# Own programs for the first four passes and for the draining steps of a 32-group pipeline, with W1 loaded ahead of x

## The chip, the cores and the metric

The kernel runs on one core of one Trainium2 chip, in one launch. The metric is the device time in microseconds (us), the median of several executions. The profile comes from one further execution. The engines are PE (matrix products), DVE (vector), ACT (scalar activation), POOL (GpSimd) and SP, which in this kernel only issues transfers. Each engine runs its own stream of instructions in order, and semaphores make one stream wait for another.

## What is computed

There are 128 graphs of 128 nodes with 256 features. `x` is [128, 128, 256], `adj` is [128, 128, 128] and holds edge weights, many of them zero. Two layers follow one another, each with a residual and a normalisation without gain:

```
# layer 1: two hypergraph convolutions
H  = (adj != 0);  w = adj[:, 0, :]
conv(x, W, b) = 1/(H w) * H @ ( 1/(colsum H) * (H^T @ (x @ W^T)) ) + b
h  = layer_norm(relu(conv(x, W1, b1)), gamma, beta)      # 512 hidden
x1 = norm(x + conv(h, W2, b2) + x)
# layer 2: attention with 8 heads of 32
scores = (q @ k^T) * 32**-0.5 * (adj + adj)              # masked by multiplication
y  = softmax(scores) @ v @ Wo^T + bo
out = norm(x1 + y)
```

## The kernel before

Four graphs make a group, so there are 32 groups (`GROUPS`). One group's work is cut into five stages: **front** (transpose the adjacency, form the incidence matrix and its degrees, the propagator `PT`, and `px`, x carried over it), **back** (the hidden product `a0`..`a3` with W1, relu and its statistics, `pr0`..`pr3`, the second product `o20`, `o21` with W2, the first residual and its normalisation to `x1`), **proj** (`xt`, the transposed x1, then q, k, v and the scores `sm`), **attn** (the softmax, the context `c0`..`c3` with the turned exponentials, its transpose `ct`, the output product `y0`, `y1`) and **done** (the last normalisation and the store). All products are split into a high and a low half, so each is three products: hi times hi, hi times lo, lo times hi.

One pass of the program works on five groups at a time, one in each stage: front of n+1, back of n, proj of n-1, attn of n-2 shifted once more (n-3 for done). A hardware loop (`Fori`) runs the full pass 28 times. Ahead of it stand four passes in which the later stages have no group yet (the fill), behind it three in which the early stages have none left (the drain). In the kernel before, fill, loop and drain on each engine are the same function `emit`, with the parts of absent stages left out, and the very last pass is `emit_last`.

The PE writes into four PSUM banks in turn (`RING = 4`). The order of the tiles in `TILES` decides which tile takes which bank, and `claim` makes PE wait until the tile that stands four places ahead in that order has been read. A second area, `scores`, holds one pair of graphs of scores at a time.

POOL subtracts the row maximum (`subtract_max`), and takes the high half from the exponentials (`exponentials_low`, on DVE for the last group). SP turns the high and the low halves with transposing transfers (`turn_high`, `turn_low`), eight for a group, and `context` waits for both halves of its graph. POOL forms `res2` = x1 + bo (`residual2`), which before waits until the previous group's `z2` (output plus residual) has read it. `inverse_root` is POOL's power of -1/2.

In the first pass also the weights are made ready: W1's halves; W2 times gamma, less its column means (`weight_products` on PE, `centred_weights` on DVE); and the halves of the four projection weights (`projection_halves`, `projections_low`).

Of the kernel before, what the change touches and what calls it, by code (L numbers as in the profile page):

```python
# [32 lines left out]
F32 = mybir.dt.float32  # L33
# [19 lines left out]
LAST_TILES = ["c0", "c1", "c2", "c3", "ct0", "ct1", "y0", "y1"]  # L53
# [3 lines left out]
class Section:  # L57

    def __init__(self, front, back, proj, attn, done, first_use, shift, before):
        self.front, self.back, self.proj, self.attn, self.done = front, back, proj, attn, done
        self.first_use, self.shift = first_use, shift
        self.order = list(before)
        for tile in TILES if proj is not None or front is not None else LAST_TILES:
            group = front if tile in FRONT else back if tile in BACK else proj if tile in PROJ else attn
            if group is not None:
                self.order.append((tile, group))  # L70
        self.tiles = [tile for tile, _ in self.order[len(before):]]

    def bank(self, tile):
        return (self.shift + self.tiles.index(tile)) % RING

    def full(self, tile):

        return self.first_use + (self.shift + self.tiles.index(tile)) // RING + 1

    def before(self, tile):  # L80

        at = len(self.order) - len(self.tiles) + self.tiles.index(tile) - RING
        return self.order[at] if at >= 0 else None
# [7 lines left out]
def gnn_kernel(nc, x, adj, w1t, w2t, w_proj, b1, vec_cols, vec_rows, out):  # L91
# [11 lines left out]
    with ctx:  # L103
# [3 lines left out]
        def sem(name):  # L107
# [91 lines left out]
        edge_w_turned, edge_w_step, products_in, products_ready = (  # L199
            sem("edge_w_turned"), sem("edge_w_step"), sem("products_in"), sem("products_ready"))  # L200
# [46 lines left out]
        def sections(eng, emit, emit_last):  # L247

            tiles, last = 0, []

            def section(front, back, proj, attn, done):
                nonlocal tiles, last
                s = Section(front, back, proj, attn, done, tiles // RING, tiles % RING, last)
                tiles, last = tiles + len(s.tiles), s.order[-RING:]
                return s

            emit(section(0, None, None, None, None))
            emit(section(1, 0, None, None, None))
            emit(section(2, 1, 0, None, None))
            emit(section(3, 2, 1, 0, None))  # L260
            steps, uses = GROUPS - 4, len(TILES) // RING
            assert len(TILES) % RING == 0 and [tile for tile, _ in last] == TILES[-RING:]
            with eng.Fori(3, GROUPS - 1) as n:

                last = Section(n, n - 1, n - 2, n - 3, None, 0, 0, []).order[-RING:]
                emit(Section(n + 1, n, n - 1, n - 2, n - 3, (n - 3) * uses + tiles // RING, tiles % RING, last))
            tiles += steps * len(TILES)
            last = Section(GROUPS - 1, GROUPS - 2, GROUPS - 3, GROUPS - 4, None, 0, 0, []).order[-RING:]
            emit(section(None, GROUPS - 1, GROUPS - 2, GROUPS - 3, GROUPS - 4))
            emit(section(None, None, GROUPS - 1, GROUPS - 2, GROUPS - 3))  # L270
            emit_last(section(None, None, None, GROUPS - 1, GROUPS - 2))
# [5 lines left out]
        def _(sp):  # L277
            sp.dma_start(w_nat[0:N, :], adj[:, 0, :]).then_inc(edge_w_loaded, 16)
            sp.dma_start(adj_in[:], adj_g[:, 0:G, :]).then_inc(adj_loaded, 16)
            sp.dma_start(vectors[:], vec_cols).then_inc(vectors_loaded, 16)  # L280
            sp.dma_start(b1_rows[:], b1.rearrange("(a n) -> a n", a=1).partition_broadcast(128)).then_inc(vectors_loaded, 16)
            sp.dma_start(x_in[:], x_g[:, 0:G, :]).then_inc(x_loaded, 16)
            sp.dma_start(w1_in.rearrange("p (t n) -> p t n", t=DT),
                         w1t.rearrange("(t p) n -> p t n", p=128)).then_inc(w1_loaded, 16)
            sp.dma_start(w2_in.rearrange("p (t n) -> p t n", t=HT_),
                         w2t.rearrange("(t p) n -> p t n", p=128)).then_inc(w2_loaded, 16)
# [18 lines left out]
            
            def store(o):
                sp.wait_ge(y_ready, G * o + G)
                sp.dma_start(out_g[:, bass.ds(o * G, G), :], y_out[:]).then_inc(stored, 16)
# [16 lines left out]
            load_x(2)  # L325
            load_adj(3)
            load_x(3)
            turn_high(0, 0)
            load_mask(1)
            turn_low(0, 0)  # L330
            turn_high(0, 1)
            turn_low(0, 1)
            turn_high(0, 2)
            turn_high(0, 3)
            load_adj(4)
            turn_low(0, 2)
            turn_low(0, 3)
            load_x(4)
            with sp.Fori(3, GROUPS - 2) as n:
# [22 lines left out]
            turn_high(GROUPS - 3, 0)  # L362
            load_mask(GROUPS - 2)
            turn_low(GROUPS - 3, 0)
            turn_high(GROUPS - 3, 1)
            turn_low(GROUPS - 3, 1)
            turn_high(GROUPS - 3, 2)
# [5 lines left out]
            load_mask(GROUPS - 1)  # L373
            turn_low(GROUPS - 2, 0)
            turn_high(GROUPS - 2, 1)
            turn_low(GROUPS - 2, 1)
            turn_high(GROUPS - 2, 2)
            turn_high(GROUPS - 2, 3)
            turn_low(GROUPS - 2, 2)
            turn_low(GROUPS - 2, 3)  # L380
            store(GROUPS - 3)
            turn_high(GROUPS - 1, 0)
            turn_low(GROUPS - 1, 0)
            turn_high(GROUPS - 1, 1)
            turn_low(GROUPS - 1, 1)
            store(GROUPS - 2)
# [4 lines left out]
            store(GROUPS - 1)  # L391
            sp.wait_ge(stored, 16 * GROUPS + 16)
# [3 lines left out]
        def _(pe):  # L396
# [42 lines left out]

            def weight_products():  # L440

                pe.wait_ge(products_in, 5)
                pe.wait_ge(edge_w_step, 2)
                mm(prep_bank[0][:], mean_w[:], v_squares, start=True, stop=True)
                for t in range(HT_):
                    mm(prep_bank[1][:, 0:D], mean_w[:], w2_gamma[:, t * D:(t + 1) * D], start=t == 0, stop=t == HT_ - 1)
# [133 lines left out]
            def output(s, j, pair):  # L580
                tile = f"y{pair}"
                bank = claim(s, tile)
                pe.wait_ge(ct_lo, 2 * j + 2)
# [5 lines left out]

            def emit(s):  # L590
                f, b, p, j, o = s.front, s.back, s.proj, s.attn, s.done
                front, back, proj, attn, done = (n is not None for n in (f, b, p, j, o))
                if back:
                    hidden(s, b, 0)
                    hidden(s, b, 1)
                if proj:
                    x1_transposed(s, p, 0)
                    x1_transposed(s, p, 1)
                if back:
                    hidden(s, b, 2)  # L600
                    hidden(s, b, 3)
                if back and not later(b):
                    weight_products()
                if proj:
                    queries_keys(s, p, "q", WQ, 0)
                    queries_keys(s, p, "q", WQ, 1)
                    queries_keys(s, p, "k", WK, 0)
                if front:
                    incidence_transposed(s, f)
                if proj:  # L610
                    queries_keys(s, p, "k", WK, 1)
                if attn:
                    context(s, j, 0)
                if back:
                    propagate_r(s, b, 0)
                    propagate_r(s, b, 1)
                    propagate_r(s, b, 2)
                if proj:
                    score_pair(s, p, 0)
                if back:  # L620
                    propagate_r(s, b, 3)
                if attn:
                    context(s, j, 1)
                if back:
                    second_conv(s, b, 0)
                    second_conv(s, b, 1)
                if attn:
                    context(s, j, 2)
                    context(s, j, 3)
                if front:  # L630
                    shared_edges(s, f, 0)
                    shared_edges(s, f, 1)
                if attn:
                    context_transposed(s, j, 0)
                    context_transposed(s, j, 1)
                if proj:
                    score_pair(s, p, 1)
                if front:
                    propagate_x(s, f, 0)
                if attn:  # L640
                    output(s, j, 0)
                    output(s, j, 1)
                if proj:
                    values(s, p, 0)
                if front:
                    propagate_x(s, f, 1)
# [750 lines left out]
```

## Time and profile before

| | us |
|---|---|
| median of 3 runs | 1269.36 (1269.04 to 1270.93) |
| profiled execution, its own time | 1268.02 |
| its span, first to last instruction | 1265.9 |
| PE busy in the span | 1197.4 (95%) |
| DVE / POOL / ACT busy | 1102.4 / 986.6 / 843.7 |
| granted TensorE clock, mean | 0.975 of full |

Busy time is an average over three stretches with different limits: the fill up to the loop's first hidden product, the loop, and the drain. The granted clock has two levels, 1.0 (2.4 GHz) and 0.5 (1.2 GHz); a value between is a mean over a stretch.

### The profile page before, as it was taken

How to read it: one execution, taken by the hardware profiler on the slowest of the kernel's cores; microseconds unless marked ns; L12 is line 12 of the kernel's file. 1: busy time of each engine (PE TensorE's matmuls, PEld its weight loads, DVE VectorE, ACT ScalarE, POOL GpSimd, SP SyncE). 2: the span in 40 equal slices, each digit the busy share in tenths (PEclk: the TensorE clock that was granted, in tenths of full speed). 3: DMA queues.
4: the chain of work that ended last, by engine and by line, in shares of the span. 5: the costliest groups of instructions: out<-in, count | busy, mean ns of one | idle time of the engine just before them, and what ended most of it. 6: DMA issues, size and time to landing. Idle time of an engine off the chain costs nothing.

```text
span 1265.9 us, 35426 instructions
## 1 busy us (share of the span) xinstructions
PE 1197.4 (95%) x12183; PEld 1084.5 (86%) x12183; DVE 1102.4 (87%) x2652; ACT 843.7 (67%) x1478; POOL 986.6 (78%) x753
## 2 busy tenths in 40 slices
PE   6799999999999999999999999999999999999743
PEld 5689898899998989999898999989899998988742
DVE  5778999999999999999999999999999999998763
ACT  3355768666677776667777666676866667787543
POOL 3558788888888888888888888888888888888550
PEclk9899999999999999999999999999999999999875
DMA  4013554344345434444553344455334435443334
GB/s 136 33 37 74 101 117 100 92 99 98 81 109 116 112 87 99 99 88 94 116 116 87 95 99 99 83 116 116 93 95 100 97 79 116 116 99 71 80 67 92
DMA packets 340360, 120.50 MB, mean 95 GB/s; under 512 B 272624, under 2 KB 339824, under 8 KB 340336
## 3 DMA queue, kind: packets, MB, share of 16 engines
q1 hardware_dynamic: 340336, 120.18, 41.7%
q8 instruction: 15, 0.25, 0.1%
q14 instruction: 9, 0.07, 0.0%
HBM read 36.25 MB, written 16.78 MB: 42 GB/s over the span
## 4 chain that ended last, share of the span: by engine, by line
PE 91%; DVE 2%; POOL 2%; issue 2%; ACT 1%; DMA 1%; SPq 0%; ACTq 0%; POOLq 0%; DVEq 0%
PE ring L433 57%; PE ring L502 9%; PE ring L568 6%; PE scores L557 5%; PE ring L484 5%; PE ring L577 3%; PE ring L522 3%; PE ring L468 2%; PE ring L459 1%; DMA p_nat<-in_w1t 1%; POOL res L1297 1%; POOL res L1290 0%; ACT x L751 0%; DVE mx L1064 0%; DMA p_lo<-p_nat 0%
## 5 line engine op out<-in xcount | busy, mean ns | idle before, releaser
L1315 POOL TENSOR_TENSOR p_nat<-sm,p_nat 128x1024 f16<-128x1024 f32 x124 | 265.7, 2153 | 87.1 <-ACT sm L743 87.1
L1309 POOL TENSOR_TENSOR sm<-sm,mx 128x1024 f32<-128x1024 f32 x128 | 241.4, 1896 | 0.0
L1245 POOL TENSOR_TENSOR z_rstd<-z_var,neg_half 128x2 f32<-128x2 f32 (+1 forms) x96 | 78.5, 817 | 106.5 <-DVE z_var L1005 82.4
L1057 DVE TENSOR_TENSOR sm<-scores,adj_mask 128x1024 f32<-128x1024 f32 x128 | 153.2, 1218 | 7.7 <-PE scores L557 7.7
L1064 DVE TENSOR_REDUCE mx<-sm 128x8 f32<-128x1024 f32 x128 | 155.0, 1212 | 0.0
L735 ACT ACTIVATE p_nat<-sm,p_bias 128x1024 f16<-128x1024 f32 x128 | 147.0, 1148 | 1.6 <-POOL sm L1309 1.6
L743 ACT ACTIVATE sm<-sm,p_bias 128x1024 f32<-128x1024 f32 x128 | 147.2, 1150 | 1.2
L673 ACT ACTIVATE PT<-ring 128x256 f32<-128x256 f32 x64 | 24.0, 383 | 178.9 <-PE ring L468 178.7
L502 PE MATMUL ring<-PTr,r 128*128 128x128 f32 x1024 | 130.2, 280 | 0.0
L673 ACT ACTIVATE v_hi<-ring 128x512 f16<-128x512 f32 x64 | 38.4, 599 | 134.7 <-PE ring L433 134.7
L502 PEld LDWEIGHTS ring<-PTr,r 128*128 128x128 f32 x1024 | 119.2, 192 | 3.8
L568 PE MATMUL ring<-v_hi,p_hi 128*128 128x33 f16 x1024 | 88.6, 179 | 25.7 <-issue 15.2
L568 PEld LDWEIGHTS ring<-v_hi,p_hi 128*128 128x128 f16 x1024 | 79.9, 96 | 36.6 <-issue 35.2
L960 DVE TENSOR_TENSOR pr_lo<-ring,pr_hi 128x512 fp32r<-128x512 f32 x128 | 82.2, 684 | 19.2 <-ACT pr_hi L673 19.2
L953 DVE SCALAR_TENSOR_TENSOR r<-ring,node_scale,b_rows 128x512 f32<-128x512 f32 x128 | 92.4, 741 | 5.9 <-PE ring L433 5.8
L433 PE MATMUL ring<-w_hi,pr_hi 128*128 128x256 f32 x512 | 86.2, 292 | 5.8 <-DVE w_lo L896 5.8
L968 DVE BATCH_NORM_STATS2 r_stats<-r 128x6 f32<-128x512 f32 x128 | 84.7, 684 | 7.3 <-ACT r L703 7.3
L568 PE MATMUL ring<-v_hi,p_lo 128*128 128x33 f16 x1024 | 87.8, 178 | 0.0
L568 PE MATMUL ring<-v_lo,p_hi 128*128 128x33 f16 x1024 | 87.7, 178 | 0.0
L433 PE MATMUL ring<-w_hi,px_hi 128*128 128x512 f32 x256 | 84.8, 412 | 2.9 <-DVE px_lo L960 1.9
L1303 POOL TENSOR_TENSOR res<-x,b_rows 128x1024 f32<-128x1024 f32 x32 | 76.2, 2381 | 13.8 <-DVE z L1015 13.8
L433 PE MATMUL ring<-w_lo,pr_hi 128*128 128x256 f32 x512 | 83.6, 286 | 0.0
(148 smaller groups left out, 3744.2 us busy)
## 6 DMA issues: line engine op xcount, KB each, us to landing
x_in<-in_x SPq DMA_DIRECT2D x32, 512.0 KB, 3.7
out_dram<-y_out SPq DMA_DIRECT2D x32, 512.0 KB, 4.3
adj_in<-in_adj SPq DMA_DIRECT2D x32, 256.0 KB, 3.1
adj_mask<-in_adj SPq DMA_DIRECT2D x32, 256.0 KB, 2.9
p_hi<-p_nat SPq DMA_TRANSPOSE x128, 3.1
p_lo<-p_nat SPq DMA_TRANSPOSE x128, 3.3
p_nat<-in_w_proj SPq DMA_DIRECT2D x1, 1024.0 KB, 10.6
p_nat<-in_w1t SPq DMA_DIRECT2D x1, 512.0 KB, 7.2
```

The lines of the kernel that those rows point to most:

```text
L433: last = mm(dst, a, b, start=(m == 0), stop=(m == len(pairs) - 1))
L502: last = mm(bank[:, t * C:(t + 1) * C], r[:, g, t * C:(t + 1) * C], PTr[:, g, :], start=True, stop=True)
L568: last = mm(bank[:, h * (HD + 1):(h + 1) * (HD + 1)], pT[a][:, g, h % QT * DT + h // QT, :], v[b][:, g, h, :], start=m == 0, stop=m == 2)
L735: nc.scalar.activation(p_nat[:, 0, g, :, :].rearrange("p h c -> p (h c)"), sm[:, g, :, :, :].rearrange("p h t c -> p (h t c)"), ACT.Exp, b ...
L743: nc.scalar.activation(rows, rows, ACT.Exp, bias=p_bias[:]).then_inc(p_all, 1)
L953: V.scalar_tensor_tensor(out=r[:, g, :], in0=bank[:], scalar=node_scale[:, g:g + 1], in1=b1_rows[:], op0=ALU.mult, op1=ALU.add).then_inc(p ...
L960: V.tensor_tensor(halves[1], bank[:], halves[0].bitcast(F32), ALU.subtract).then_inc(lo_sem, 1)
L968: V.bn_stats(r_stats[:, g, :], r[:, g, :]).then_inc(r_stats_ready, 1)
L1057: V.tensor_tensor(sm[:, g, :, :, :], scores[:, :, g % 2, :, :], adj_mask[:, g, :].unsqueeze(1).unsqueeze(1).broadcast_to([128, QT, DT, C]) ...
L1064: V.tensor_reduce(mx[:, g, :, :], sm[:, g, :, :, :], AX.X, ALU.max).then_inc(mx_ready, 1)
L1309: P.tensor_tensor(sm[:, g, :, :, :], sm[:, g, :, :, :], mx[:, g, :, :].unsqueeze(3).broadcast_to([128, QT, DT, C]), ALU.subtract).then_inc ...
L1315: P.tensor_tensor(p_nat[:, 1, g, :, :].rearrange("p h c -> p (h c)"), sm[:, g, :, :, :].rearrange("p h t c -> p (h t c)"), p_nat[:, 0, g, ...
```

## The change

1. The order of the tiles in the fill and in the drain is written out (`FIRST`, 78 entries, and `LAST`, 50), and each engine has a program of its own for both (`emit_first(a, b, c, d)`, `emit_last(a, b, c, d)`), in which stages of different passes may interleave. The full pass in the loop keeps its order and its banks: 78 tiles stand ahead of it, as before.
2. At the start W1 is loaded ahead of x, and both ahead of the small vectors. ACT takes the high half of W1 after the first propagators and no longer ahead of them.
3. W2's column means have a product and a semaphore of their own (`weight_means`, `means_ready`).
4. In the drain the `res2` of the last group but one is written into `x_in`, which is free by then.
5. The last group's tail works on pairs of graphs: `ct` is transposed pair by pair, so that `y0` needs only the first pair; statistics, inverse root, normalisation and store are done for each pair.
6. SP's order of turns, loads and stores in fill and drain is changed.

```
+FIRST = [("ht", 0), ("skip", 0), ("s0", 0), ("s1", 0), ("ht", 1), ("px0", 0), ("px1", 0), ("a0", 0), ("a1", 0),
+         ("a2", 0), ("a3", 0), ("pr0", 0), ("s0", 1), ("s1", 1), ("pr1", 0), ("pr2", 0), ("pr3", 0), ("px0", 1),
+         ("o20", 0), ("o21", 0), ("skip", 1), ("px1", 1), ("a0", 1), ("ht", 2), ("a1", 1), ("a2", 1), ("skip", 2),
...
@@ sync
             sp.dma_start(adj_in[:], adj_g[:, 0:G, :]).then_inc(adj_loaded, 16)
+            sp.dma_start(w1_in ...).then_inc(w1_loaded, 16)
+            sp.dma_start(x_in[:], x_g[:, 0:G, :]).then_inc(x_loaded, 16)
+            sp.dma_start(w2_in ...).then_inc(w2_loaded, 16)
             sp.dma_start(vectors[:], vec_cols).then_inc(vectors_loaded, 16)
...
@@ tensor
+            def weight_means():
+                pe.wait_ge(products_in, HT_)
+                for t in range(HT_):
+                    last = mm(prep_bank[1][:, 0:D], mean_w[:], w2_gamma[:, t * D:(t + 1) * D], start=t == 0, stop=t == HT_ - 1)
+                last.then_inc(means_ready, 1)
...
+            def emit_first(a, b, c, d):
...
+                weight_means()
+                weight_products()
+                propagate_r(b, 0, 0)
+                shared_edges(b, 1, 0)
+                shared_edges(b, 1, 1)
+                propagate_r(b, 0, 1)
+                propagate_r(b, 0, 2)
+                propagate_r(b, 0, 3)
+                propagate_x(b, 1, 0)
+                second_conv(b, 0, 0)
...
+            def emit_last(a, b, c, d):
...
+                x1_transposed(b, GROUPS - 1, 0)
+                x1_transposed(b, GROUPS - 1, 1)
+                output(a, GROUPS - 3, 0)
+                output(a, GROUPS - 3, 1)
+                queries_keys(b, GROUPS - 1, "q", WQ, 0)
...
+                output(c, GROUPS - 1, 0, False)
+                output(c, GROUPS - 1, 1, False)
...
@@ vector, the end of the weights in emit_first
+                hidden_variance(b, 0)
+                row_constants()
+                centred_weights()
+                pr_low(b, 0, 0)
+                node_degrees(b, 1, 0)
+                node_degrees(b, 1, 1)
...
@@ gpsimd
             def residual2(s, j, again):
-                if again:
-                    pool.wait_ge(z2_ready, 2 * j)
+                if last_but_one(j):
+                    pool.wait_ge(px_hi, 2 * GROUPS)
+                    pool.wait_ge(x_doubled, GROUPS)
+                elif again:
+                    pool.wait_ge(z2_ready, 2 * j - 2 if isinstance(j, int) and j == GROUPS - 1 else 2 * j)
```

Three places of the engines' orders are shown, each before and after.

On PE, at the very start. `ring<-ident,adj_in` is the transpose of an adjacency, `ring<-U,HT` the propagator, `ring<-PT,x_in` the product `px`. Before:

```order
L459 MATMUL ring<-ident,adj_in 128x128 [waits adj_loaded]
L459 MATMUL ring<-ident,adj_in 128x128 x3
L468 MATMUL ring<-U,HT 128x130 [waits u_ready,wg_ready]
L468 MATMUL ring<-U,HT 128x130
L484 MATMUL ring<-PT,x_in 128x128 [waits x_loaded,pt_ready]
L484 MATMUL ring<-PT,x_in 128x128 x3
```

After:

```order
L487 MATMUL ring<-U,HT 128x130 [waits u_ready,wg_ready]
L487 MATMUL ring<-U,HT 128x130
L478 MATMUL ring<-ident,adj_in 128x128 [waits adj_loaded,ht_ready]
L478 MATMUL ring<-ident,adj_in 128x128 x3
L503 MATMUL ring<-PT,x_in 128x128 [waits x_loaded,pt_ready]
L503 MATMUL ring<-PT,x_in 128x128 x3
L503 MATMUL ring<-PT,x_in 128x128 [waits x_loaded,pt_ready,node_step]
L503 MATMUL ring<-PT,x_in 128x128 x3
L447 MATMUL ring<-w_hi,px_hi 128x512 [waits w1_ready,px_lo,node_step]
```

The transposes of group 1's adjacency have moved ahead of group 0's `px`, with their wait for the second load of `adj_in`.

On POOL, at the end of the program. `sm<-sm,mx` is `subtract_max`, `p_nat<-sm,p_nat` is `exponentials_low`, `res<-x,b_rows` is `residual2`. Before, from group 30's low halves:

```order
L1315 TENSOR_TENSOR p_nat<-sm,p_nat 128x1024 x2
L1303 TENSOR_TENSOR res<-x,b_rows 128x1024
L1309 TENSOR_TENSOR sm<-sm,mx 128x1024 x3
L1245 TENSOR_TENSOR z_rstd<-z_var,neg_half 128x4
L1264 TENSOR_TENSOR z_shift<-z_neg,z_rstd 128x4
L1309 TENSOR_TENSOR sm<-sm,mx 128x1024
```

After:

```order
L1770 TENSOR_TENSOR p_nat<-sm,p_nat 128x1024 x2
L1689 TENSOR_TENSOR z_rstd<-z_var,neg_half 128x4
L1716 TENSOR_TENSOR z_shift<-z_neg,z_rstd 128x4
L1764 TENSOR_TENSOR sm<-sm,mx 128x1024 x4
L1689 TENSOR_TENSOR z_rstd<-z_var,neg_half 128x4
L1716 TENSOR_TENSOR z_shift<-z_neg,z_rstd 128x4
L1758 TENSOR_TENSOR res<-x,b_rows 128x1024
L1689 TENSOR_TENSOR z_rstd<-z_var,neg_half 128x2
L1709 TENSOR_TENSOR z_shift<-z_neg,z_rstd 128x2
```

The four subtractions of the last group now stand together, ahead of `residual2` and of its wait for `z2`.

On SP, the last turns and stores. Before:

```order
L313 DMA_TRANSPOSE p_hi<-p_nat 128x8x128
L319 DMA_TRANSPOSE p_lo<-p_nat 128x8x128
L313 DMA_TRANSPOSE p_hi<-p_nat 128x8x128
L319 DMA_TRANSPOSE p_lo<-p_nat 128x8x128
L308 DMA out_dram<-y_out 128x4x256
L313 DMA_TRANSPOSE p_hi<-p_nat 128x8x128
```

After:

```order
L332 DMA_TRANSPOSE p_lo<-p_nat 128x8x128 x2
L326 DMA_TRANSPOSE p_hi<-p_nat 128x8x128 x3
L332 DMA_TRANSPOSE p_lo<-p_nat 128x8x128
L326 DMA_TRANSPOSE p_hi<-p_nat 128x8x128
L332 DMA_TRANSPOSE p_lo<-p_nat 128x8x128
L321 DMA out_dram<-y_out 128x4x256
L317 DMA out_dram<-y_out 128x2x256 x2
```

Two low halves now stand ahead of the first high half, and the store of group 30 has moved behind all eight turns of group 31.

## Rows read from the trace of the kernel before

**Rows 1.** The page, span and PE's busy tenths in 40 slices.

```profile
span 1265.9 us, 35426 instructions
...
PE   6799999999999999999999999999999999999743
```

**Rows 2.** Busy time and clock of the fill, the loop and the drain.

```profile
core 0: us, PE busy (x) PEld busy (x) DVE busy (x) ACT busy (x) POOL busy (x), PEclk, DMA share, GB/s
0.00:126.00 126.00, 102.83 (x815) 91.42 (x816) 90.62 (x214) 57.25 (x107) 73.72 (x75) 0.95 0.27 70
126.00:1153.80 1027.80, 1027.35 (x10643) 933.73 (x10642) 945.37 (x2297) 729.92 (x1288) 860.54 (x645) 1.00 0.44 100
1153.80:1265.90 112.10, 67.24 (x730) 59.38 (x728) 66.39 (x143) 56.50 (x83) 52.37 (x35) 0.78 0.40 80
```

**Rows 3.** Timeline of PE: first hidden product of loop and drain.

```profile
126.00 0.63 PE L433 MATMUL ring<-w_hi,px_hi 128*128 128x512 f32 x2
...
1153.79 0.63 PE L433 MATMUL ring<-w_hi,px_hi 128*128 128x512 f32 x2
```

**Rows 4.** The chain that ended last, one pass: start, us, what.

```profile
607.31 7.04 PE ring L433 x30
616.79 2.77 PE ring L502 x24
622.35 5.85 PE ring L433 x48
```

**Rows 5.** Timeline of the fill: start, us, engine, line, operation [idle before].

```profile
9.13 1.80 SPq L295 DMA_DIRECT2D adj_in<-in_adj  x1
...
12.12 2.07 PE L468 MATMUL ring<-U,HT 128*128 128x130 f32 x8 [6.83 <-ACT U L688]
...
13.98 2.62 PE L484 MATMUL ring<-PT,x_in 128*128 128x128 f32 x16
...
17.17 0.70 PE L433 MATMUL ring<-w_hi,px_hi 128*128 128x512 f32 x2 [0.56 <-issue]
...
28.23 0.42 DVE L881 COPY u_rows<-scores 128x256 f32<-128x256 f32 x1 [1.92 <-PE scores L451]
...
33.67 1.41 DVE L891 TENSOR_TENSOR sm<-sm,scores 128x256 f32<-128x256 f32 x4
...
38.03 1.19 PE L433 MATMUL ring<-w_hi,pr_hi 128*128 128x256 f32 x4 [5.82 <-DVE w_lo L896]
```

**Rows 6.** The tile adj_in in the first 40 us, issue to landing.

```profile
DMA to landing us min/median/max: 2.9/4.2/7.9
```

**Rows 7.** Busy time and clock of three short stretches, columns as in rows 2.

```profile
12.00:14.00 2.00, 1.88 (x9) 1.91 (x10) 0.19 (x2) 0.94 (x3) 2.00 (x2) 1.00 1.10 351
...
36.00:38.00 2.00, 0.00 (x0) 0.00 (x1) 1.89 (x2) 0.00 (x0) 2.00 (x3) 0.50 0.00 0
38.00:42.00 4.00, 3.97 (x18) 4.00 (x19) 1.39 (x1) 2.05 (x4) 3.65 (x5) 0.50 0.00 0
```

**Rows 8.** Timeline of PE, groups 1 and 0 in the fill.

```profile
51.90 0.71 PE L433 MATMUL ring<-w_hi,px_hi 128*128 128x512 f32 x2 [1.90 <-DVE px_lo L960]
...
67.07 2.84 PE L502 MATMUL ring<-PTr,r 128*128 128x128 f32 x24
```

**Rows 9.** Timelines of the drain: PE, POOL, SP and ACT.

```profile
1192.69 1.67 PE L522 MATMUL ring<-ident,x 128*128 128x128 f32 x8 [2.74 <-ACT x L751]
...
1203.34 0.19 PE L568 MATMUL ring<-v_hi,p_hi 128*128 128x33 f16 x1
...
1223.75 2.38 POOL L1303 TENSOR_TENSOR res<-x,b_rows 128x1024 f32<-128x1024 f32 x1 [13.29 <-DVE z L1015]
1226.10 5.59 POOL L1309 TENSOR_TENSOR sm<-sm,mx 128x1024 f32<-128x1024 f32 x3
...
1243.11 1.24 SPq L319 DMA_TRANSPOSE p_lo<-p_nat  x1
...
1260.52 2.07 ACT L758 ACTIVATE y_out<-z,z_shift,z_rstd 128x256 f32<-128x256 f32 x4 [9.93 <-POOL z_shift L1264]
```

**Rows 10.** The page's costliest groups: row maximum on DVE.

```profile
L1064 DVE TENSOR_REDUCE mx<-sm 128x8 f32<-128x1024 f32 x128 | 155.0, 1212 | 0.0
```

More of the change, by code:

```diff
@@ L64, in __init__ @@
         self.front, self.back, self.proj, self.attn, self.done = front, back, proj, attn, done
[L65 to L71, printed above, removed]
+        self.order = steady(front, back, proj, attn) if order is None else order
@@ L73, in bank, with place @@
+        self.first_use, self.shift, self.earlier = first_use, shift, before
+    def place(self, tile):
+        group = self.front if tile in FRONT else self.back if tile in BACK else self.proj if tile in PROJ else self.attn
+        return self.order.index((tile, group))
     def bank(self, tile):
-        return (self.shift + self.tiles.index(tile)) % RING
+        return (self.shift + self.place(tile)) % RING
     def full(self, tile):
-        return self.first_use + (self.shift + self.tiles.index(tile)) // RING + 1
+        return self.first_use + (self.shift + self.place(tile)) // RING + 1
@@ L80, in before, with steady @@
     def before(self, tile):
-        at = len(self.order) - len(self.tiles) + self.tiles.index(tile) - RING
-        return self.order[at] if at >= 0 else None
+        at = self.place(tile) - RING
+        return self.order[at] if at >= 0 else self.earlier[at] if self.earlier else None
+def steady(front, back, proj, attn):
+    group = {**{t: front for t in FRONT}, **{t: back for t in BACK}, **{t: proj for t in PROJ}, **{t: attn for t in ATTN}}
+    return [(tile, group[tile]) for tile in TILES]
@@ L86, in later, with last_but_one @@
+def last_but_one(group):
+    return isinstance(group, int) and group == 128 // 4 - 2
 def later(group):
@@ L578, in context_transposed, with context_transposed_pair, output @@
                 last.then_inc(bank_full[s.bank(tile)], 1)
-            def output(s, j, pair):
+            def context_transposed_pair(s, j, pair):
+                tile = f"ct{pair}"
+                bank = claim(s, tile)
+                pe.wait_ge(cx_ready, G * j + 2 * pair + 2)
+                for t in range(DT):
+                    for g in (0, 1):
+                        at = (2 * t + g) * C
+                        last = nc.tensor.transpose(bank[:, at:at + C], cx[:, 2 * pair + g, t * C:(t + 1) * C], ident[:])
+                last.then_inc(bank_full[s.bank(tile)], 1)
+            def output(s, j, pair, whole=True):
                 tile = f"y{pair}"
                 bank = claim(s, tile)
-                pe.wait_ge(ct_lo, 2 * j + 2)
+                pe.wait_ge(ct_lo, 2 * j + 2 if whole else 2 * j + pair + 1)
                 for g in (0, 1):
@@ L602, in emit @@
[L602 to L632, printed above, removed]
```

1061 lines of the change are left out of this document (757 added, 304 removed), and 11 rows, old and new, of tables (FIRST, LAST).

## The prediction

> **What bounds the kernel now.** I read the page first. PE stands at nine tenths or more in every slice but the first two and the last three [rows 1], so the question is what those ends cost. Busy time by stretch gives that [rows 2]: from the loop's first hidden product at 126.00 to that of the first draining pass at 1153.79 [rows 3] PE is busy for 1027.35 of 1027.80 us at full clock. That is 28 passes of 36.7 us, bound by PE. The change leaves this pass as it is, so I take nothing from it and add nothing.
>
> The other two stretches are 126.0 and 112.1 us long, with 102.8 and 67.2 us of PE work at a mean clock of 0.95 and 0.78 [rows 2]. The clock makes some of that work longer than it need be. So the whole that could be given back is under 70 us, and what counts is which wait ends last in each stretch. For PE's unit costs I use the chain through one pass of the loop [rows 4]: 30 products of 512 columns, five tiles of a0 or q0 kind, take 7.04 us, so 1.4 for a tile; three pr tiles take 2.77, 0.92 each; the 48 products of the second convolution take 5.85, so a tile of 12 such products (v or y) takes 1.46. For the small pieces (a transposed tile 0.45, a score pair 1.1, a context tile 0.6) I use estimates from the rest of a pass: 36.7 less the large pieces leaves about 13 for 19 of them.
>
> **The fill, step by step.** *The first hidden product gets later.* Before, the propagator's products start at 12.12, after 6.83 us of idle PE, px at 13.98 and the hidden product at 17.17 [rows 5], so px to hidden is 3.2. The new order frees ACT of W1's copy ahead of the propagators, which would let px start near 10. But in PE's queue the transposes of group 1's adjacency now stand ahead of px, and they wait for the second load of adj_in. That load is issued at 9.13, behind all the weights [rows 5], and lands 7.9 us later, at 17.0 [rows 6]. The bytes ahead of it are the same in the new order, so I keep 17.0. Queued behind the wait are px, hence ACT's and DVE's halves of it, hence the hidden product. With 0.5 for the transposes, px starts at 17.5 and the hidden product at about 20.5, which is 3.3 later than before.
>
> *W2 comes out at about the same time.* Hidden 5.6 (to 26.1); the weight products took 28.2 - 17.2 - 5.7 = 5.3 [rows 5] and are not less work when cut in two (31.4); the row constants, four DVE instructions between 0.15 and 0.7, 1.8 (33.2), and they still stand ahead of the centring, so its own early semaphore buys nothing here; centring to the low half 38.03 - 33.67 = 4.4 [rows 5] (37.6). Before it was 38.0.
>
> *What the gate now holds.* By the ring, pr2 claims pr0's bank, and pr_low of pr0 stands behind the centring on DVE. So PE has pr0, the two propagator tiles and pr1 to do until about 34, idles for 4, and then does pr2, pr3 and px before the second convolution, at about 41 against 38.03. On the other side the propagators and px of group 1 are then done, which before came behind it. Before, the clock was at 0.50 in 36 to 42 after the idle time [rows 7]; I count the same loss here, 2.2: half of those 4 busy us, and a little beyond. Second convolution to 49.1, px1 to 50.1: the hidden product of group 1 starts at 50.1 instead of 51.90 [rows 8]. From there to pr of group 1: hidden 5.6, transposes 0.9 and 0.4, q and k 5.6, so 62.6 against 67.07 [rows 8], since the wait for x1 now lies under other work. To the loop it is one pass (36.7) and a pass without the context and its followers (17.4) at PE's pace, 54.1; before it was 126.0 - 67.07 = 58.9, with waits. I add 0.8 for waits I don't see. The loop starts at 117.5: **the fill gives 8.5.**
>
> **The drain.** I count from its start at 1153.8. Before, x1 of the last group is transposed at 38.9, its q and k are done at 49.5 (1203.34), and its first subtract_max runs at 72.3 (1226.10), because POOL's queue has residual2 ahead of it, which waited 13.29 us for z2 of group 30, and the scores' second pair stands behind the context on PE [rows 9]. The last low half is turned at 89.3 (1243.11) and the end is 22.8 behind that.
>
> After: up to x1's transpose PE has four hidden tiles 5.6, xt 0.9, q and k 5.6, four contexts 2.4, two score pairs 2.2, pr 3.7, the convolution 5.85, v 2.9, ct 1.0: 30.2, with 1.5 of waits 31.7. x1's chain behind the convolution (residual, statistics, POOL's root, ACT) is no longer queued behind the output product's work and ends at about 31.3. Output product 2.9 and q, k 5.6, with 0.9 of waits for v and xt halves: q and k end at 41.1, 8.4 earlier. Then score pair 1.1, two masks and one row maximum at 1.2 each (1212 ns [rows 10]; a mask costs the same to within the need): subtract_max of group 31 starts at 46.6, **25.7 earlier**. It writes over sm and needs nothing of z2, and residual2, moved behind it, is due only at the output product. DVE decides what follows: masks, maxima, contexts of group 30 and four exponentials_low share its queue, and the last maximum ends at 55.3, so subtract_max ends at 57.2, the exponentials at 59.7, the last low half at 61.3. SP is late next: both high halves are queued behind the low half of graph 1 (57.1), a turn takes 1.24 to issue [rows 9] and about 1.35 with its gap, so the sixth behind it starts at 65.2 and not at 61.4. From the first subtract to the last turn it is 18.6 against 17.0 before: 24.1 earlier.
>
> The tail of 22.8 shortens by pairs: one pair's transposes less (1.0), y0 started under the second pair's halves (1.0), two of four statistics and aggregations (1.0), a root of two columns (0.3), half of the 2.07 of the normalisation [rows 9] (1.0), 4.3 in all. Normalising and storing group 30 now stands ahead of group 31's pair, and comes out about equal. So the end is at 65.2 + 18.5 = 83.7; with 1.8 of slip 85.5: **the drain gives 26.6.** Its cover: if PE is at half clock in y30 and in the contexts, that hides behind the turns; without the turns it would cost some 3.
>
> **Nothing for the rest.** The pair stores, the changed load order of x and adj for groups 3 and 4 (adj of group 4 is issued at the loop's start and lands in 2.9 to 4.2 us [rows 6]; its transpose stands behind nine tiles, 10.7 us of PE) and the turns' order for groups 0, 29 and 30 are hidden by PE's work; if one is not, it costs 1 to 3.
>
> **A rule against the trace.** After the idle 6.83 us at the start the clock was 1.00 at once [rows 5, 7], so I price the new first wait of 8 us without a slow clock. The Trainium skill, "TensorE: Matmul & The Clock Gate", Part 1 (The HAM clock gate), says that half rate is the default state and only activity lifts it. By that rule the first hidden products run slow and the result would be about 2 us more. The trace disagrees with it at the start and agrees at 36 to 42.
>
> **The sum.** 1268.0 (the profiled execution's own time) - 8.5 - 26.6 = 1232.9; the median of the runs is 1.3 above that execution, so 1234.
>
> **Rivals.**
> - *The fill gives nothing*: the later hidden product (3.3) is carried through, and one more slow stretch (2.2) and waits for px_low and x1 eat the rest. For it: both first gates are unchanged or later. Against: the waits after 67 that go. 1234 + 8.5 = 1242.5. Chance 0.18.
> - *The clock falls in the new first wait*: before, 5.8 idle us ended at 0.50, and 4 us at that level [rows 7] cost 2.2. 1236. Chance 0.12.
> - *adj_in lands sooner*, because W1 and x go first and the small broadcasts later: hidden at 17.2 and all behind it 3 earlier, 1231. Chance 0.08.
> - *The drain is bound by DVE and SP more than I see*, each late exponential passing on 1 to 2 us: ten in sum, 1244. Chance 0.09.
> - *Slower*: the loop is entered with the engines at other distances, and settles at a longer pass, POOL or DVE late at each claim. Each 0.1 us a pass costs 2.8; it decides at 35.1 / 28 = 1.25 us a pass, and gives for example 1276 at 1.5. Against it: PE is busy 1027.35 of 1027.80 while DVE and POOL have 82 and 167 us free [rows 2]. Chance 0.02.
> - *The change does nothing*: the end is set by PE's total and waits only change place, 1269. PE's idle 45 us in the drain speak against it [rows 2]. Chance 0.02.
>
> My forecast, 1226 to 1240 with its own small errors, has 0.49. The range 1222 to 1248 takes in the fill without gain, the sooner load and part of the bound drain, and leaves out under 2 in 10. What a measurement can tell from no change is about 0.2%, or 2.5 us. Faster 0.95, within 0.03, slower 0.02.
>
> **What the new profile should show.** The first px at about 17.5, released by adj_in's load, and the first hidden product near 20.5; a wait of some 4 us on PE ahead of pr2; the loop's first hidden product at 114 to 121; a pass of 36.7; POOL's four subtractions together, 46 to 47 us into the drain; SP's turns of group 31 back to back; 84 to 88 us from the drain's start to the end. The prediction is wrong if the drain's chain runs through a queue that I have as hidden, or if the loop's pass changes.

## The result and the profile after

| | before | after |
|---|---|---|
| median of 4 runs, same chip, us | 1270.14 (1269.04 to 1271.7) | 1235.22 (1233.88 to 1239.68) |
| profiled execution, its own time | 1268.02 | 1234.01 |
| its span | 1265.9 | 1231.6 |
| granted TensorE clock, mean | 0.975 | 0.990 |

The ratio is 0.973, 95% interval 0.9702 to 0.9759: 34.9 us less. The forecast was 1234, in a range of 1222 to 1248.

The page of the changed kernel, its span and PE's busy tenths:

```profile
span 1231.6 us, 35435 instructions
...
PE   5899999999999999999999999999999999999985
```

Busy time of its three stretches, cut at the first hidden products of the loop and of the drain:

```profile
core 0: us, PE busy (x) PEld busy (x) DVE busy (x) ACT busy (x) POOL busy (x), PEclk, DMA share, GB/s
0.00:116.78 116.78, 99.89 (x815) 90.01 (x816) 89.95 (x214) 56.34 (x107) 73.73 (x75) 0.99 0.29 74
116.78:1144.51 1027.73, 1027.32 (x10642) 933.73 (x10641) 945.61 (x2297) 730.30 (x1288) 861.29 (x645) 1.00 0.44 100
1144.51:1231.60 87.09, 65.89 (x730) 58.67 (x728) 66.54 (x145) 56.56 (x83) 52.29 (x37) 0.88 0.57 104
```

Against [rows 2], the fill went from 126.00 to 116.78 (9.2 less, forecast 8.5), the loop from 1027.80 to 1027.73 (forecast: nothing), the drain from 112.10 to 87.09 (25.0 less, forecast 26.6). PE's busy time fell by 3 in the fill and by 1.4 in the drain, while the mean clock rose from 0.95 to 0.99 and from 0.78 to 0.88. The rest, 6.3 and 23.7 us, is waiting that went.

The timeline of its fill, in the rows that answer to [rows 3, 5, 8]. Here and in the timelines below, rows between those shown are left out.

```profile
7.84 1.18 SPq L303 DMA_DIRECT2D adj_in<-in_adj  x1
7.88 2.07 PE L487 MATMUL ring<-U,HT 128*128 128x130 f32 x8 [2.61 <-ACT U L825]
16.02 1.09 PE L478 MATMUL ring<-ident,adj_in 128*128 128x128 f32 x4 [6.07 <-DMA adj_in<-in_adj]
16.90 3.57 PE L503 MATMUL ring<-PT,x_in 128*128 128x128 f32 x16
20.27 0.71 PE L447 MATMUL ring<-w_hi,px_hi 128*128 128x512 f32 x2
...
35.43 1.59 DVE L1150 TENSOR_TENSOR w_lo<-sm,w_hi 128x1024 fp32r<-128x1024 f32 x1
37.67 3.52 PE L521 MATMUL ring<-PTr,r 128*128 128x128 f32 x16 [3.69 <-DVE pr_lo L1214]
48.43 0.72 PE L447 MATMUL ring<-w_hi,px_hi 128*128 128x512 f32 x2
64.86 3.34 PE L521 MATMUL ring<-PTr,r 128*128 128x128 f32 x25
```

The first two waits are those of the prediction: `px` stands behind the transposes, which wait 6.07 us for `adj_in`, and 3.69 us of idle PE stand ahead of `pr2`. Both are new places; the waits that they replace were 6.83 and 5.82 [rows 5], and 2.61 of the first still stands ahead of the propagators.

The drain, in rows that answer to [rows 9]:

```profile
1175.88 1.03 PE L541 MATMUL ring<-ident,x 128*128 128x128 f32 x8
1191.22 5.76 POOL L1764 TENSOR_TENSOR sm<-sm,mx 128x1024 f32<-128x1024 f32 x3 [0.30 <-DVE mx L1319]
1200.35 1.90 POOL L1764 TENSOR_TENSOR sm<-sm,mx 128x1024 f32<-128x1024 f32 x1 [3.37 <-DVE mx L1319]
1200.79 2.54 DVE L1294 TENSOR_TENSOR p_nat<-sm,p_nat 128x1024 f16<-128x1024 f32 x1
1206.19 1.21 DVE L1294 TENSOR_TENSOR p_nat<-sm,p_nat 128x1024 f16<-128x1024 f32 x1
1216.50 2.35 POOL L1758 TENSOR_TENSOR res<-x,b_rows 128x1024 f32<-128x1024 f32 x1
```

`residual2` (L1758) no longer stands ahead of the subtractions, and its own wait has no follower: the output product comes later.

SP's turns of the last group, from the same timeline:

```profile
1198.90 5.75 SPq L332 DMA_TRANSPOSE p_lo<-p_nat  x2
1204.76 4.03 SPq L326 DMA_TRANSPOSE p_hi<-p_nat  x3
1208.90 2.25 SPq L332 DMA_TRANSPOSE p_lo<-p_nat  x1
1211.25 1.25 SPq L326 DMA_TRANSPOSE p_hi<-p_nat  x1
1212.61 1.27 SPq L332 DMA_TRANSPOSE p_lo<-p_nat  x1
```

The first row holds two turns and some 3 us of waiting between them, for the low half of graph 1, which DVE finishes at 1203.33. Six more are queued behind it, back to back.

### The profile page after: what moved, and what is told of

Same layout as the page of the kernel before. It is cut to its first block, busy times and chain, and to the rows that moved or that the text cites. A ratio compares the mean times of both kernels' runs of the same rounds, so it can differ in the third digit from the quotient of the medians.

```text
span 1231.6 us, 35435 instructions
## 1 busy us (share of the span) xinstructions
PE 1193.1 (97%) x12183; PEld 1082.4 (88%) x12183; DVE 1102.1 (89%) x2654; ACT 843.2 (68%) x1478; POOL 987.3 (80%) x755
## 4 chain that ended last, share of the span: by engine, by line
PE 94%; DVE 2%; ACT 2%; issue 1%; DMA 1%; SPq 1%; POOL 0%; ACTq 0%; POOLq 0%; DVEq 0%
PE ring L447 58%; PE ring L521 10%; PE ring L587 6%; PE scores L576 6%; PE ring L503 5%; PE ring L596 2%; PE ring L541 2%; PE ring L487 2%; PE ring L478 1%; DMA adj_in<-in_adj 1%; DVE p_nat L1294 0%; ACT p_nat L872 0%; ACT k L859 0%; ACT r L840 0%; ACT q L859 0%
## 5 line engine op out<-in xcount | busy, mean ns | idle before, releaser
L587 PEld LDWEIGHTS ring<-v_hi,p_hi 128*128 128x128 f16 x1024 | 79.7, 96 | 20.5 <-issue 19.1
L840 ACT ACTIVATE r<-r 128x512 f32<-128x512 f32 x128 | 76.9, 626 | 8.3 <-DVE r L1207 8.3
```

What stands on the lines that cost most here:

```text
L587: last = mm(bank[:, h * (HD + 1):(h + 1) * (HD + 1)], pT[a][:, g, h % QT * DT + h // QT, :], v[b][:, g, h, :], start=m == 0, stop=m == 2)
```

## The experiments

All ran beside the kernel before on the same chip; its medians there were 1268.4 to 1268.7. I compare medians of 4 runs each. The changed kernel's 1235.22 was measured where the kernel before took 1270.14, so a difference of an experiment from it is good to 1 or 2 us and not better; e6, which differs from it in one place that has no effect, gave 1235.19 beside e7, e8 and e9.

**The halves of the change alone.** `e1_fill_only` has the old drain, `e2_drain_only` the old fill:

```
 e1: def emit_last(a, b, c, d):        e2: def emit_first(a, b, c, d):
-        ... the new program           -        ... the new program
+        emit_old(a)                   +        for s in (a, b, c, d):
+        emit_old(b)                   +            emit_old(s)
+        emit_last_old(c)
 (and SP's order and the tiles' table of that end as before)
```

> The changed kernel with the drain of before: PE, ACT, DVE, POOL and SP run the old order behind the loop, with the old wait of residual2 and without pairs. Theory (fill and drain give back separately, at 9.2 and 25.0 us in the profile): the loop's first hidden product at about 116.8, the drain 112 us long, a median near 1260. Rival (the drain's length depends on how the loop was entered, or the fill's gain is lost by the end): the drain is not within 1 us of 112, or the time is at 1268 or more.

> The changed kernel with the fill of before: old start loads, old orders and old turns in the first four passes. The column means keep their own semaphore, which gates nothing here. Theory: the loop's first hidden product at about 126, the drain 87 us, a median near 1244.5. Rival as for the run with the new fill alone: the sum of both parts is off from the whole by more than 2 us.

Measured: 1261.01 (ratio 0.9943, 0.9926 to 0.9959) and 1243.60 (0.9811, 0.9795 to 0.9827), so 7.6 and 25.0 us. In the profiles e1 enters the loop at 118.44, 1.7 later than the changed kernel with the same fill, and its drain takes 112.7; e2 enters at 124.64, 1.4 sooner than the kernel before with the same orders, and its drain takes 86.8. Both drains have the length that they had in the two main profiles to within 0.7, so they don't hang on how the loop was entered. A start of the loop, though, differs by 1.4 to 1.7 between profiles of the same orders. The sum of the two gains is 32.5; the whole gave 34.9 in its own comparison and its twin e6, below, 33.2. The two ends add to within 1 to 2.5 us, which the medians of kernels on different chips don't settle, and three quarters of the gain is the drain's.

**The first wait of the fill.** Two ways of taking it away. `e3_adj_sooner` issues group 1's adjacency ahead of the four projection weights:

```
@@ sync
+            sp.wait_ge(ht_ready, 1)
+            sp.dma_start(adj_in[:], adj_g[:, G:2 * G, :]).then_inc(adj_loaded, 16)
             sp.dma_start(proj_in ...
...
-            load_adj(1)
```

> The changed kernel, with the second load of adj_in issued ahead of the load of the four projection weights, nothing else. Theory (the first px waits on PE behind the transposes that wait for this load, and everything up to the second convolution hangs on it): the load lands near 11, the first hidden product is released by W1's low half near 14 in place of 20.3, the loop starts 5 to 6 us earlier, median 1229 to 1230. Rival (a second gate behind it, the projection weights' squares or the row constants, takes the gain): under 2 us.

`e4_ht_later` puts the transposes behind the first hidden product (and DVE's incidence behind the hidden variance, ACT's edge weights behind the scaled propagator; the table `FIRST` follows, and DVE gets a wait for the small vectors ahead of the pre-activation):

```
@@ tensor, emit_first
-                incidence_transposed(b, 1)
                 propagate_x(a, 0, 0)
...
                 hidden(b, 0, 3)
+                incidence_transposed(b, 1)
                 weight_means()
```

> The changed kernel, with the transposes of group 1's adjacency on PE moved from ahead of px to behind the hidden product of group 0, and the matching steps on DVE and ACT moved with them; the load itself stays last. Theory (the position in PE's queue, not the load, is what costs): first hidden product near 14, loop start 5 to 6 us earlier as with the sooner load, median 1229 to 1230. Rival (the steps moved to DVE's and ACT's busy stretch ahead of the centring cost as much as the gate): under 2 us, though the first hidden product is early.

Measured: 1230.5 (0.9706, 0.969 to 0.9723) and 1228.4 (0.9687, 0.9671 to 0.9703). PE in the fill of `e3_adj_sooner`:

```profile
11.48 1.09 PE L479 MATMUL ring<-ident,adj_in 128*128 128x128 f32 x4 [1.57 <-DMA adj_in<-in_adj]
12.36 3.60 PE L504 MATMUL ring<-PT,x_in 128*128 128x128 f32 x16
15.74 0.74 PE L448 MATMUL ring<-w_hi,px_hi 128*128 128x512 f32 x2
```

and of `e4_ht_later`:

```profile
9.63 2.44 PE L503 MATMUL ring<-PT,x_in 128*128 128x128 f32 x16
13.79 0.71 PE L447 MATMUL ring<-w_hi,px_hi 128*128 128x512 f32 x2 [1.71 <-POOL w_lo L1657]
...
31.62 3.44 PE L521 MATMUL ring<-PTr,r 128*128 128x128 f32 x16 [3.69 <-DVE pr_lo L1214]
```

The first hidden product comes 4.5 and 6.5 us sooner, the loop starts 4.6 and 6.2 sooner (112.18 and 110.57), and the medians are 4.7 and 6.8 lower than the changed kernel's. So a microsecond at the first hidden product is here a microsecond of the whole: the gate at `pr2` moves with it, with the same 3.69 ahead in both. In e4 the wait for the load is gone and the next late thing is POOL's low half of W1. In e3 the product came at 15.74 and not near 14 as expected, since the transposes and the sixteen `px` products ahead of it still take their 4.3 us behind the load, and the time is 0.5 above the expected range.

**The means' own product.** `e6_means_joined` puts the means back behind the other weight products, with the same semaphore:

```
 def weight_products():
...
+                for t in range(HT_):
+                    last = mm(prep_bank[1][:, 0:D], mean_w[:], w2_gamma[...], ...)
+                last.then_inc(means_ready, 1)
...
-                weight_means()
                 weight_products()
```

> The changed kernel, with the column means' products put back between the squares and beta's products, behind both waits, so that nothing uses their early end. Theory (the row constants stand ahead of the centring on DVE and wait for the last product anyway): the low half of W2 comes out at the same time within 0.3 us and the median stays at the changed kernel's within its noise. Rival (the own product brings something): 2 us or more slower.

Measured: 1235.19 (0.9742, 0.9726 to 0.9758), the changed kernel's time, and PE's row at `pr2` in it:

```profile
37.48 3.48 PE L524 MATMUL ring<-PTr,r 128*128 128x128 f32 x16 [3.69 <-DVE pr_lo L1216]
```

**Centring first.** `e9_centre_and_halves` uses that early semaphore: DVE centres W2 ahead of the row constants, and ACT halves the projections behind `pr_high`:

```
@@ vector                              @@ scalar
-                row_constants()       -                projection_halves()
                 centred_weights()                      pr_high(b, 0, 1)
                 pr_low(b, 0, 0)                        pr_high(b, 0, 2)
+                row_constants()                        pr_high(b, 0, 3)
                                       +                projection_halves()
```

> The changed kernel, with the row constants on DVE behind the centring and the first low half of pr, and ACT's projection halves behind the four high halves of pr. Theory (the row constants, waiting for the last weight product, hold the centring and with it pr2's bank; 3.7 us of idle PE and a stretch at half clock follow): the low half of W2 3 to 4 us sooner, no wait over 1 us ahead of pr2, the second convolution's start 3 us sooner, median 3 to 5 us lower. Rival (the projections' halves, now later, are waited for at q and k or delay the first residual on DVE by as much): under 1 us.

Measured: 1238.01 (0.976, 0.9744 to 0.9776), 2.8 slower than the changed kernel, so this theory fell. Its timeline on PE and DVE:

```profile
30.97 2.63 DVE L1148 CAST w_hi<-sm 128x1024 fp32r<-128x1024 f32 x1
35.52 1.16 PE L521 MATMUL ring<-PTr,r 128*128 128x128 f32 x8 [0.93 <-DVE pr_lo L1214]
41.90 2.08 PE L521 MATMUL ring<-PTr,r 128*128 128x128 f32 x8 [5.22 <-DVE rs L1196]
...
41.68 0.16 DVE L1196 TENSOR_TENSOR rs<-ring,node_inv 128x2 f32<-128x2 f32 x1 [4.00 <-POOL res L1742]
```

The gate at `pr2` opened as meant (0.93 of waiting in place of 3.69), though the low half of W2 was done only 2.1 us sooner (34.87 against 37.02) and not 3 to 4. A longer gate stood one tile on: `rs` of group 1 may be written only when POOL has used group 0's (`row_term`); POOL had that behind `scale_values`, which waits for the row constants that I had moved back; and on DVE `pr_low` of pr1 stands behind `rs`.

`e10_row_term_first` tests this reading with one more edit:

```
@@ gpsimd, emit_first
                 bias_x(0)
-                scale_values()
                 row_term(0)
+                scale_values()
```

> As the kernel that centred W2 ahead of the row constants and halved the projections behind pr (1238.0, slower than the changed kernel by 3), with one more edit: POOL forms group 0's row term ahead of the scaling of v's and the output's weights. If the new wait of 5.22 us ahead of pr3 was POOL's scaling (2.5 us) standing ahead of the row term that DVE's rs of group 1 waits for, then rs comes at about 39 and not 41.7, the wait shrinks to under 2.7, and the time is 1233 to 1235, the changed kernel's or just under. Rival: the row constants themselves are too late behind the centring (they end at 36.8), and the wait only shrinks by 1 or less: 1237 to 1238. What no outcome can bring is more than the 2.8 us that the gate ahead of pr2 gave back.

Measured: 1235.43 (0.9737, 0.972 to 0.9753), 2.6 less than e9 and 0.4 above the expected range. PE in it:

```profile
34.66 1.16 PE L521 MATMUL ring<-PTr,r 128*128 128x128 f32 x8 [0.94 <-DVE pr_lo L1214]
37.65 1.16 PE L521 MATMUL ring<-PTr,r 128*128 128x128 f32 x8 [1.83 <-DVE rs L1196]
...
47.92 1.16 PE L503 MATMUL ring<-PT,x_in 128*128 128x128 f32 x8 [0.98 <-DVE px_lo L1214]
```

The wait shrank from 5.22 to 1.83, so the reading holds. The time is the changed kernel's: what `pr2` gave came back ahead of `pr3` and of group 1's `px`.

**The order of the turns.** `e7_turns_ready` issues the eight turns of group 31 in the order in which their halves come ready (the calls `turn_low` and `turn_high`, written short):

```
-            low 0, low 1, high 0, high 1, high 2, low 2, high 3, low 3
+            high 0, high 1, low 0, high 2, low 1, high 3, low 2, low 3
```

> The changed kernel, with SP's eight turns of the last group in the order in which their halves become ready: high 0, high 1, low 0, high 2, low 1, high 3, low 2, low 3. Theory (SP's queue, blocked by the low half of graph 1, sets the last context's time: the last low half is there at 1207.4 and its turn issues at 1212.6): the last turn issues 3 to 4 us sooner in the drain, and the end 2.5 to 3.5 sooner, some of it kept by the store of group 30 ahead of the last pairs. Rival (DVE's low halves set it): the last turn's issue and the end move by under 1 us.

Measured: 1229.95 (0.9696, 0.968 to 0.9712), 5.3 less than the changed kernel. SP in it, whose drain starts at 1144.65:

```profile
1194.42 3.45 SPq L326 DMA_TRANSPOSE p_hi<-p_nat  x2
1198.86 1.23 SPq L332 DMA_TRANSPOSE p_lo<-p_nat  x1
1200.34 1.23 SPq L326 DMA_TRANSPOSE p_hi<-p_nat  x1
1203.37 1.23 SPq L332 DMA_TRANSPOSE p_lo<-p_nat  x1
...
1207.46 2.05 SPq L332 DMA_TRANSPOSE p_lo<-p_nat  x1
```

The last turn is issued 62.8 us into the drain instead of 68.1, 5.3 sooner where 3 to 4 were expected (and 2.5 to 3.5 for the end), and is now limited by DVE's last low half (1206.14 + 1.21 = 1207.35), no longer by SP's queue. In the changed kernel that half was ready at 1207.40 and its turn issued at 1212.61: the 5.2 between them are what the new order gives back.

**The pairs of the tail.** `e8_no_pairs` handles group 31's tail as one group again, in the same positions:

```
-                output_stats_pair(GROUPS - 1, 0)
-                output_variance_pair(GROUPS - 1, 0)
-                output_stats_pair(GROUPS - 1, 1)
-                output_variance_pair(GROUPS - 1, 1)
+                output_stats(GROUPS - 1)
+                output_variance(GROUPS - 1)
 (ct, its halves, root, normalisation and store likewise)
```

> The changed kernel without the pairs in the last group's tail: transposes by feature half, statistics, roots, normalisation and store whole, as before. Theory: from the last turn's issue to the end it is 22.8 us as before and not 19.0, so 3.5 to 4.5 us slower. Rival (the last store of group 30 and its landing gate the last normalisation whichever way the tail is cut): within 1.5 us.

Measured: 1239.40 (0.9771, 0.9754 to 0.9787), 4.2 more than the changed kernel. Its last low half is turned at 1214.21, 68.6 us into its drain as against 68.1, and the end is 24.1 behind that, against 19.0:

```profile
1214.21 1.25 SPq L332 DMA_TRANSPOSE p_lo<-p_nat  x1
```

**The best of them.** `c2_ht_turns` has the edits of e4 and e7, `c3_all` those and e10's (which hold e9's).

> The two edits that gained alone, together: the transposes of group 1's adjacency behind the first hidden product, and the turns of group 31 in the order in which their halves come ready. If the one works in the fill and the other in the drain, with the loop between them unchanged at 1027.7, the gains add: 6.8 (1235.2 to 1228.4) and 5.3 (1235.2 to 1229.95), so 1223.1, within 1221.5 and 1225. The loop then starts at some 110.6 and the last low turn is issued 63.5 behind the drain's start. Rival: part of either gain is how the engines' distances at the loop's entry fall out (the same code of the fill entered the loop anywhere from 116.6 to 118.4), and the sum is short by 2 or more.

> All edits together: transposes of group 1's adjacency later, turns in order of readiness, centring ahead of the row constants with POOL's row term ahead of the scaling, and the projections halved behind pr. If the gate ahead of pr2 is worth something once the row term is no longer late, 1221 to 1223, 1 to 2 under the version with the two edits alone. Rival: the gate ahead of pr2 only changes place again (ahead of pr3, by ACT's pr_high or POOL's row term), 1223 to 1226, no better or slower than the two edits.

Measured: 1223.88 (1222.78 to 1224.9; ratio 0.9646, 0.963 to 0.9662) and 1222.62 (1221.85 to 1226.58; 0.9631, 0.9615 to 0.9648). The two gains add: the sum said 1223.1. The further edits of c3 can't be told from nothing, as in e10. PE in c3, whose profiled execution was its slowest (1226.58), at `pr3` and group 1's `px`:

```profile
31.44 1.16 PE L521 MATMUL ring<-PTr,r 128*128 128x128 f32 x8 [1.84 <-DVE rs L1196]
...
41.74 1.16 PE L503 MATMUL ring<-PT,x_in 128*128 128x128 f32 x8 [2.55 <-DVE px_lo L1214]
```

c2 is 11.3 us faster than the changed kernel and 44.8 faster than the one before, by the simpler edit.

## Why the prediction was right, and where it was not

**The first hidden product gets later: right, as forecast (20.5; measured 20.27), by the wait named.** e3 and e4 show it to be the cause: with the wait shortened or gone the product comes at 15.74 and 13.79. The load took 8.0 us to land, as before [rows 6], but was issued at 7.84 and not at 9.13, so it released PE at 16.02, 1.0 sooner than the 17.0 of the sum; 0.9 for the transposes, forecast 0.5, and 3.4 from `px` to the hidden product, where the sum has 3.0, took 0.8 of that back. So the rival *adj_in lands sooner* came true by 1 of its 3 us and changed next to nothing; e3, where the load is issued sooner still, gives the 1231 that it was priced at (1230.5).

**W2 at about the same time; its own semaphore buys nothing: right.** The low half was done at 37.0 against a forecast of 37.6, and e6 gives 1235.19 without the early product. What I didn't see is that using the semaphore buys nothing either (e9, e10): two more things, `rs` for `pr3` and the low half of `px`, are due within a few microseconds of the gate.

**The gate at pr2: right.** 3.69 us of idle PE against "some 4". The hidden product of group 1 started at 48.43 against 50.1, `pr` at 64.86 against 62.6, the loop at 116.78 against 117.5. About half of the 1.7 by which the first came sooner is the slow clock, priced at 2.2: the sixteen products behind the wait took 3.52 us and not the 2.1 of the full pace, so it cost 1.4. Between the first two the sum was 3.9 short: 16.4 us and not 12.5, of which 2.8 are group 2's propagators (62.03) and the first score pair (63.76), with 0.8 of waits, which stand ahead of `pr` in the new order and which I had counted behind it. From `pr` to the loop it was accordingly 51.9 and not 54.9. So the 0.7 at the loop's start is in part errors that cancel. The same code of the fill also entered the loop between 116.78 and 118.44 in the profiled executions (here and e1), so a hit within 0.7 is in part luck.

**The loop is unchanged: right**, 1027.73 against 1027.80.

**The drain: right in mechanism, 1.6 short in size.** `x1`'s transpose came at 31.4 (forecast 31.7), the end of q and k at 41.0 (41.1), the first subtraction at 46.7 (46.6). The terms that the prediction names for the last step add up to 45.8 and not to 46.6; the 0.8 that they lack was there, as a context tile of group 30 ahead of the scores (0.9 with its wait). Of the 25.6 by which the subtraction comes sooner, 8.5 are there at the end of q and k. The other 17.1 go with the new order of scores and contexts and with `residual2`, which stood directly ahead of it with its wait of 13.29 [rows 9]. No run takes these edits apart, so their shares are not shown.

The term that was mis-sized is the last one, "the sixth behind it starts at 65.2": it started at 68.1. Of these 2.9, 1.7 are the low half of graph 1, ready at 58.8 and not 57.1, 1.3 of it because its instruction took 2.54 us and not about 1.2; and 1.2 are the turns, 9.3 us for six steps and not 8.1, since one of them took 2.25 to issue. The slip of 1.8 that I had added took up part of the 2.9. That SP's queue and not DVE is late there, which the prediction says (65.2 against a half that is ready at 61.4), is shown by e7: only the order of the turns differs, and 5.3 us go. The queue's part was put at 3.8 and is 5.2 (68.1 against a half that is ready at 62.9).

The tail behind it took 19.0, forecast 18.5. The pairs in it were priced at 4.3, and e8 measures 4.2 by the medians; by the profiles its tail without pairs is 5.1 longer than 19.0 and 1.3 longer than the 22.8 of before, so there the pairs bring 5.1 and the new order around them takes 1.3, which the prediction had as "about equal". These two errors cancel in part as well.

**The clock rule.** My sentence that the clock was 1.00 at once rested on the granted clock alone, and that wasn't enough. The changed kernel in two stretches, behind the 6.07 and the 3.69 us of idle PE:

```profile
16.00:18.00 2.00, 1.98 (x10) 2.00 (x11) 0.00 (x0) 0.00 (x0) 1.91 (x3) 1.00 0.00 0
...
38.00:40.00 2.00, 2.00 (x11) 2.00 (x11) 1.21 (x7) 0.87 (x3) 1.85 (x3) 0.50 0.02 4
```

The granted clock is 1.00 (the level of 2.4 GHz) in the one and 0.50 (1.2 GHz) in the other, and yet 10 and 11 products of the same size fit into each; the 16 of `px` took 3.57 us, the 16 of `pr` 3.52. In the loop, 8 such products take 1.05:

```profile
628.57 1.05 PE L503 MATMUL ring<-PT,x_in 128*128 128x128 f32 x8
```

So the products at the start did run slowly, some 1.5 us in all for `px`, though the record of the clock doesn't show it. It was so before the change too: the 8 propagator products took 2.07 there [rows 5], and 1.14 in the loop. The Trainium skill, "TensorE: Matmul & The Clock Gate", Part 1 (The HAM clock gate), gives half rate as the default state and warns that the trace's clock events can be unreliable: by the durations both agree with this start. The rival *the clock falls in the new first wait*, priced at 2 above the forecast, is not borne out, for the slow start doesn't hang on that wait: the same 16 products took 3.60 in e3 behind 1.57 us of idle PE and 3.62 in c3 behind none, but 2.87 in e9 behind 6.63; in e4 and c2, which have the order of c3 there, it was 2.44 and 3.12. It cost the forecast little because I took the distance from `px` to the hidden product, 3.2, from a row of before in which the 16 products already took 2.62 [rows 5]; after, it is 3.4, so 0.2 of the 0.95 by which `px` took longer reached the hidden product.

Rivals: *the fill gives nothing* is refuted by e1 (7.6), *the drain is bound by DVE and SP more than I see* is true by 2.9 of its ten, *slower* and *the change does nothing* by the stretches above.

## What to carry to other kernels

Split a pipelined kernel's time at the loop's first and last pass before anything else: where one engine is busy throughout the loop and the change leaves its work as it is, the whole gain lies in the ends, and each end can be costed as a chain of queues. In such an end, look at the transfer queue as at an engine: eight transfers in an order other than that in which their data comes ready cost 5.3 us here, more than half of what the fill gave (9.2 in the profile, 7.6 in e1). Before an instruction is moved ahead on one engine, follow the one that is displaced to whoever waits for it on the others; e9 gained 2.8 us at one gate and lost 5.2 at the next.

## What the runs showed that I had not expected

- An instruction on DVE that reads SBUF can stand still until a running instruction of POOL has ended. The low half of graph 1 (two SBUF inputs, f16 out) took 2.54 us, where its neighbours took 1.21: POOL's subtraction (1200.35, 1.90 us) ended 1.46 behind its start, and it ended 1.08 behind that. The cast to `w_hi` took 2.63 in e9 beside a two-input POOL instruction (30.70, 2.35 us) and 1.16 in the changed kernel beside a single-input one (34.15, 0.70 us), and ended 0.55 behind POOL's instruction both times. `w_lo` behind it took 1.59 with a POOL instruction over it (34.94, 1.01 us), and 1.23 in e9, where POOL was idle. The Trainium skill, "Advanced Engine Details and Errata", VectorE Performance Modes, says that DVE's second port is shared with GpSimd and that the two block each other in the two-port modes; the cast agrees with it. So the waiting is shown by the durations; that it is the port, they do not show.
- A turn takes SP 1.23 to 1.35 us to issue in most cases and 1.4 to 2.3 in some, with nothing in its inputs to tell them apart.
- The granted clock of a short stretch can read 1.00 while products run at the pace of 0.50 (above, 10 products between 16 and 18 us at 1.00, 11 between 38 and 40 us at 0.50); their durations have to be looked at too.
